# Mixture-of-experts layer after attention: two dense batches instead of one, with sorted tiles and their weights loaded ahead by SyncE

### What does this kernel compute?

```python
x = _layernorm(x + _L0_attn_ref(x, w_q, w_k, w_v, w_o))      # x: (8, 512, 128), 16 heads of 64, causal
logits = xf @ Wg + bg                                        # 8 experts
idx = jnp.argmax(softmax(logits), axis=-1)
h = gelu(jnp.einsum('th,ehi->tei', xf, W1) + b1)             # 128 -> 128 for every expert
y = jnp.einsum('tei,eih->teh', h, W2) + b2
x = _layernorm(x + take(y, idx))                             # only the chosen expert's row counts
```

### What does the change do?

Six batches are sorted (24 tiles, at most 31 with padding, 8 groups) and two are dense. The table of tiles is therefore known one batch earlier. The weight ring has 16 tiles. SyncE, no longer ScalarE, issues the weight loads: the rows and weights of the first 16 tiles, then the other rows, then the weights of all experts; the weights of groups 4 to 7 follow as the ring comes free. The dense experts stand two per round in all eight rounds, with the second layer one round later. The lines that say which batch's rows and sums a buffer holds are left out below.

```diff
-    SORTED = (B - 1) * NT
+    DENSE = (B - 2, B - 1)
+    SORTED = (B - 2) * NT
...
-    RING = 2 * NT
+    RING = 4 * NT
...
         with ExitStack() as setup:
+            w_tile = setup.enter_context(nc.sbuf_tensor("w_tile", [P, RING, WIDE], F32))
+            xs = setup.enter_context(nc.sbuf_tensor("xs", [P, WORK, ROW], F32))
...
+            def row_of(k):
+                return sp.value_load(row_i[0:1, k:k + 1], min_val=0, max_val=E * ROOM)
+
             def load_tile(n, k):
-                row = sp.value_load(row_i[0:1, k:k + 1], min_val=0, max_val=E * ROOM)
+
+                row = row_of(k)
                 sp.dma_start(xs[:, k, :], sorted_rows[bass.ds(row, P), :]).then_inc(group_loaded[n], 16)
+                sp.dma_start(w_tile[:, k % RING, :], experts[bass.ds((row >> 12) * P, P), :]).then_inc(group_loaded[n], 16)
+
+            def load_rows(n, k):
+                sp.dma_start(xs[:, k, :], sorted_rows[bass.ds(row_of(k), P), :]).then_inc(group_loaded[n], 16)
+
+            def load_weights(n, k):
+                sp.dma_start(w_tile[:, k % RING, :], experts[bass.ds((row_of(k) >> 12) * P, P), :]).then_inc(group_loaded[n], 16)
 
             sp.wait_ge(rows_known, 1)
             sp.wait_ge(rows_sent, 16 * SORTED)
-            for n in range(GROUPS):
+            for n in range(RING // NT):
                 for k in group_tiles(n):
                     load_tile(n, k)
-                if n == 1:
-                    sp.wait_ge(v_psum, B * PAIRS)
-                    sp.dma_start(w_all[:, :, :], experts[0:E * P, :].rearrange("(e p) k -> p e k", p=P)
-                                 ).then_inc(experts_loaded, 16)
-            sp.wait_ge(last_ready, 1)
-            sp.dma_start(out[SORTED * P:TILES * P, :].rearrange("(t p) c -> p t c", p=P), out_last[:, :, :]
-                         ).then_inc(last_stored, 16)
-            sp.wait_ge(last_stored, 16)
+            for n in range(RING // NT, GROUPS):
+                for k in group_tiles(n):
+                    load_rows(n, k)
+            sp.wait_ge(k_psum, B * PAIRS)
+            sp.dma_start(w_all[:, :, :], experts[0:E * P, :].rearrange("(e p) k -> p e k", p=P)).then_inc(experts_loaded, 16)
+            for n in range(RING // NT, GROUPS):
+                sp.wait_ge(y2_psum, n - RING // NT + 1)
+                sp.wait_ge(xb_ready, n - RING // NT + 1)
+                for k in group_tiles(n):
+                    load_weights(n, k)
+            for last, d in enumerate(DENSE):
+                sp.wait_ge(last_ready, last + 1)
+                sp.dma_start(out[d * S:(d + 1) * S, :].rearrange("(t p) c -> p t c", p=P), out_last[:, last, :, :]
+                             ).then_inc(last_stored, 16)
+            sp.wait_ge(last_stored, 32)
             sp.wait_ge(stored, 16 * WORK)
...
+                    if b - 1 not in DENSE:
+                        if p == 3:
+                            normalise(b - 1)
+                        if p == 6:
+                            send_rows(b - 1, (0, 1))
+                        if p == 7:
+                            send_rows(b - 1, (2, 3))
...
+            def last_rstd(last):
+                pool.wait_ge(last_step, 4 * last + 4)
+                pool.tensor_tensor(rstd_last[:, last, :], var_last[:, last, :], minus_half[:, :], ALU.pow
+                                   ).then_inc(rstd_last_ready, 1)
+
             invert_deviation(B - 1)
-            for n in range(1, GROUPS):
+            for n in range(GROUPS):
                 second_rstd(n)
-                send_out(n - 1)
-            pool.wait_ge(last_step, 4)
-            pool.tensor_tensor(rstd_last[:, :], var_last[:, :], minus_half[:, :], ALU.pow).then_inc(rstd_last_ready, 1)
-            send_out(GROUPS - 1)
+                send_out(n)
+                if n == 5:
+                    last_rstd(0)
+            last_rstd(1)
...
+            def all_first(j):
+                last, e = j // E, j % E
                 if e == 0:
                     pe.wait_ge(experts_loaded, 16)
-                    pe.wait_ge(x1T_copied, 1)
-                if e >= 2:
-                    pe.wait_ge(all_ready, e - 1)
-                pe.matmul(all_bank[e % 2][:, :], w_all[:, e, 0:C], x1T_last[:, :], start=True, stop=True).then_inc(all_psum, 1)
-
-            def spread(e):
+                    pe.wait_ge(x1T_copied, last + 1)
+                if j >= 2:
+                    pe.wait_ge(all_ready, j - 1)
+                pe.matmul(all_bank[j % 2][:, :], w_all[:, e, 0:C], x1T_last[:, last, :], start=True, stop=True
+                          ).then_inc(all_psum, 1)
+
+            def spread(j):
+                last, e = j // E, j % E
                 if e == 0:
-                    pe.wait_ge(chosenT_ready, 2)
-                if e >= 2:
-                    pe.wait_ge(masked, e - 1)
-                pe.matmul(spread_bank[e % 2][:, :], pick[:, e, :], chosenT_b[:, :], start=True, stop=True).then_inc(spread_psum, 1)
-
-            def all_second(e):
+                    pe.wait_ge(chosenT_ready, 2 * last + 2)
+                if j == 0:
+                    pe.wait_ge(r_copied, B)
+                    pe.wait_ge(logits_copied, B)
+                if j >= 2:
+                    pe.wait_ge(masked, j - 1)
+                if j == 6:
+                    pe.wait_ge(x1T_copied, 2)
+                    pe.wait_ge(chosenT_ready, 4)
+                pe.matmul(spread_bank[j % 2][:, :], pick[:, e, :], chosenT_b[:, last, :], start=True, stop=True
+                          ).then_inc(spread_psum, 1)
+
+            def all_second(j):
+                last, e = j // E, j % E
                 if e == 0:
+
+                    pe.wait_ge(last_step, 4 * last)
                     for i in range(NT):
                         t = slice(i * P, (i + 1) * P)
-                        pe.matmul(last_bank[:, t], chosenT[:, t], b2_sb[:, :], start=(i == 0), stop=False)
-                pe.wait_ge(masked, e + 1)
+                        pe.matmul(last_bank[:, t], chosenT[:, last, t], b2_sb[:, :], start=(i == 0), stop=False)
...
             transpose_rows(0)
+            outputs_of(last_g, PAIRS - 1)
+            first_layer(0)
+            transpose_last(0)
+            transpose_chosen(0)
             pe.wait_ge(o_split, B * PAIRS)
             project_out(j_bank, range(PAIRS - 1, PAIRS))
             add_inputs(j_bank, B - 1)
-            first_layer(0)
-            pe.wait_ge(y_copied, B)
-            transpose_out()
-            for n in range(1, GROUPS + 1):
+            for n in range(1, GROUPS + 2):
                 if n < GROUPS:
                     transpose_rows(n)
-                if n == 3:
-                    transpose_last()
                 if n == 4:
-                    transpose_chosen()
-                if 4 <= n < 8:
-                    all_first(2 * n - 8)
-                    all_first(2 * n - 7)
-                second_layer(n - 1)
-                if 4 <= n < 8:
-                    spread(2 * n - 8)
-                    spread(2 * n - 7)
+                    transpose_last(1)
+                    transpose_chosen(1)
+                if n <= E:
+                    all_first(2 * n - 2)
+                    all_first(2 * n - 1)
+                if n == 1:
+                    pe.wait_ge(y_copied, B)
+                    pe.wait_ge(x1T_copied, 1)
+                    pe.wait_ge(chosenT_ready, 2)
+                    transpose_out()
+                if n <= GROUPS:
+                    second_layer(n - 1)
+                if n <= E:
+                    spread(2 * n - 2)
+                    spread(2 * n - 1)
                 if n < GROUPS:
                     first_layer(n)
-                if 5 <= n < 9:
-                    all_second(2 * n - 10)
-                    all_second(2 * n - 9)
+                if n >= 2:
+                    all_second(2 * n - 4)
+                    all_second(2 * n - 3)
...
+
+            def gelu_all(j):
+                e = j % E
+                act.wait_ge(all_psum, j + 1)
+                if j >= E:
+                    act.wait_ge(last_psum, 1)
+                act.activation(h_last[:, e, :], all_bank[j % 2][:, :], ACT.Gelu, bias=w_all[:, e, 3 * C:WIDE]
                                ).then_inc(all_ready, 1)
 
...
-            def load_weights(n):
-
-                if n >= 2:
-                    act.wait_ge(y2_psum, n - 1)
-                    act.wait_ge(xb_ready, n - 1)
-                for k in group_tiles(n):
-                    row = act.value_load(row_i[0:1, k:k + 1], min_val=0, max_val=E * ROOM)
-                    act.dma_start(w_tile[:, k % RING, :], experts[bass.ds((row >> 12) * P, P), :]
-                                  ).then_inc(weights_loaded[n], 16)
-
-            act.wait_ge(rows_known, 1)
-            load_weights(0)
             copy_rows(0)
+            round_o(last_g, PAIRS - 1)
+            copy_last(0)
+            copy_chosen(0)
             copy_y(j_bank, B)
-            load_weights(1)
```

(196 more changed lines are left out.)

20 lines of the change are left out of this document (2 added, 18 removed).

### What did one profiled run look like?

How to read it: one execution, slowest core, us unless ns; L and a number is a source line. 1 busy time by engine, 2 the same in 40 slices (tenths; PEclk the granted TensorE clock), 3 DMA queues, 4 the chain that set the end, 5 groups by cost and what they waited for, 6 DMA issues and landing times.

```text
span 845.6 us, 15351 instructions
## 1 busy us (share of the span) xinstructions
PE 753.6 (89%) x5043; PEld 522.6 (62%) x5043; DVE 564.4 (67%) x1966; ACT 530.4 (63%) x1543; POOL 385.6 (46%) x695
## 2 busy tenths in 40 slices
PE   5899999999999999999999999999999986446650
PEld 3666676667666766676667666766676664434450
DVE  3677758875887588758875887588758872332243
ACT  5678757875778577858775877578757851121120
POOL 5476435463546354625462545345524550144226
PEclk9899999999999999999999999999999997676775
DMA  9994000000000000000000000000000006532111
GB/s 300 285 307 124 2 1 2 1 14 1 1 1 14 2 1 2 13 1 2 1 14 1 1 2 11 4 2 1 11 5 1 2 14 204 131 100 58 45 40 37
DMA packets 23535, 37.11 MB, mean 44 GB/s; under 512 B 2693, under 2 KB 14481, under 8 KB 23456
## 3 DMA queue, kind: packets, MB, share of 16 engines
q1 hardware_dynamic: 16400, 25.53, 10.3%
q10 hardware_dynamic: 5040, 6.90, 2.9%
q0 software_dynamic: 2016, 3.69, 1.3%
HBM read 14.99 MB, written 21.58 MB: 43 GB/s over the span
## 4 chain that ended last, share of the span: by engine, by line
PE 87%; ACTq 3%; DVE 2%; DMA 2%; issue 2%; POOL 1%; ACT 1%; POOLq 0%; SPq 0%; DVEq 0%
PE bank L523 20%; PE bank L530 19%; PE bank L538 17%; PE bank L500 9%; PE bank L502 7%; PE bank L501 7%; PE bank L724 2%; ACTq L938 2%; DMA w_tile<-in_experts 2%; ACTq L939 2%; PE bank L770 1%; PE bank L732 1%; PE bank L753 1%; POOL out L484 1%; PE bank L557 1%
## 5 line engine op out<-in xcount | busy, mean ns | idle before, releaser
L421 POOL TENSOR_SCALAR probs<-probs,rsums 128x512 f32<-128x512 f32 (+3 forms) x512 | 264.5, 532 | 347.4 <-DVE rsums L975 346.9
L811 ACT ACTIVATE probs<-bank,negmax 128x512 f32<-128x512 f32 (+3 forms) x512 | 265.9, 527 | 66.0 <-DVE negmax L969 65.5
L969 DVE CUSTOM_DVE_ANT_0 bank<-bank,mask 128x512 f32<-128x512 f32 (+3 forms) x512 | 243.1, 507 | 89.7 <-PE bank L523 89.7
L530 PE MATMUL bank<-ident,probs 128*128 128x128 f32 x1280 | 180.5, 280 | 2.7 <-POOL probs L421 2.4
L530 PEld LDWEIGHTS bank<-ident,probs 128*128 128x128 f32 x1280 | 142.9, 142 | 51.6 <-issue 26.1
L983 DVE COPY pT<-bank 128x512 f32<-128x512 f32 (+1 forms) x192 | 123.9, 645 | 75.9 <-PE bank L530 75.9
L538 PE MATMUL bank<-pT,v_sb 128*64 128x512 f32 (+3 forms) x1024 | 152.0, 439 | 0.1
L817 ACT ACTIVATE pT<-bank 128x512 f32<-128x512 f32 (+2 forms) x192 | 94.3, 491 | 76.3 <-PE bank L530 73.5
L538 PEld LDWEIGHTS bank<-pT,v_sb 128*64 128x64 f32 x1024 | 68.0, 136 | 77.3 <-issue 59.4
L523 PE MATMUL bank<-k_hi,q_lo 64*128 64x512 f32 (+3 forms) x512 | 106.2, 412 | 0.8 <-ACT probs L811 0.8
L811 ACT ACTIVATION_READ_ACCUMULATOR probs<-bank,negmax 128x1 f32 x512 | 104.3, 204 | 0.0
(11 more groups left out here) (168 smaller groups left out, 1034.3 us busy)
## 6 DMA issues: line engine op xcount, KB each, us to landing
sorted_rows<-fill SPq DMA_DIRECT2D x1, 16770.0 KB, 63.1
w_tile<-in_experts ACTq DMA_DIRECT2D x35, 192.5 KB, 2.8
xs<-sorted_rows SPq DMA_DIRECT2D x35, 64.5 KB, 2.5
xT<-in_xT SPq DMA_DIRECT2D x1, 1792.0 KB, 10.1
w_all<-in_experts SPq DMA_DIRECT2D x1, 1540.0 KB, 10.8
out<-out_sb,xs POOLq DMA_INDIRECT x35, 2.2
wv_raw<-in_wvT SPq DMA_DIRECT2D x1, 512.0 KB, 4.2
wo_raw<-in_wo SPq DMA_DIRECT2D x1, 512.0 KB, 11.3
```

Source lines behind the costliest of these rows:

```text
L421: pool.tensor_scalar(rows, rows, rsums[:, par, i, h:h + 1], 1.0, ALU.mult, ALU.mult).then_inc(normed, 1)
L530: last = pe.transpose(t_bank[t_no][:, n * P:(n + 1) * P], probs[:, par, h, at:at + P], ident[:, :])
L811: act.activation(probs[:, par, h, rows_of(i)], s_bank[slot][h][:, 0:w], ACT.Exp, scale=-1.0, bias=negmax[:, par, i, h:h + 1], accum_out=su ...
L969: dve.tensor_tensor_reduce(out=s, in0=s, in1=mask[:, S - w:S], scale=-1.0, scalar=-MASKED, op0=ALU.add, op1=ALU.min, accum_out=negmax[:, p ...
```

### How fast was the old version?

| what | value |
|---|---|
| median time | 843.54 us |
| profiled execution: time, span | 847.32 us, 845.6 us |
| busy: TensorE, VectorE, ScalarE, GpSimd | 753.6, 564.4, 530.4, 385.6 us |
| last output matmuls of attention (line 538) end | 701.8 us |
| last dense store issued by SyncE | 837.6 us |
| mean granted TensorE clock, 650 to 700 us | 0.97 |
| mean granted TensorE clock, 720 to 740 and 770 to 780 us | 0.66 and 0.51 |
| TensorE transposes of the sorted rows (line 715), after 702 us | 8.5 us for 9 groups |
| TensorE second layer of sorted tiles (line 732), after 702 us | 11.7 us for 9 groups |
| TensorE spreading of the mask (line 760) and bias (line 766), dense | 4.6 and 2.1 us for one batch |

### Did it help?

New time over old: 0.927, so faster.

The changed kernel takes 783.58 us (median of 4 runs, 782.56 to 784.79) against 845.51 us for the kernel before in the same comparison: a ratio of 0.927, with a 95% interval of 0.9245 to 0.9296. The prediction's 812 us, with 800 to 828 us, had the direction and half of the size.

The account below looks back on a forecast made before the run. TensorE was to bound the kernel after attention (up to about 702 us): about 102 us of work ending near 804 us, closing steps of 5 and 8 us giving 817, some 5 us less for a better clock: 812 us, range 800 to 828.

Parts of the forecast that it names:

- the loads of expert weights left the rounds: Rounds after attention: ScalarE issued the loads between activations, rounds took 18.8 us each; the change takes these issues off ScalarE.
- VectorE's 36.1 us of waiting for weights: Rounds of the kernel before: VectorE, adding the bias in order, sat 36.1 us waiting for loads landing 2.8 us after issue.
- TensorE becomes the limit, with about 102 us of work at the low clock: After attention: eight groups 33 us, sixteen experts 54, dense biases and transposes 9, end of attention's projection 6.
- 5 us for a better clock: Whole kernel: some 5 us less than 817 us where a busier TensorE is granted more than the low clock.
- a round's TensorE work: Each round after attention: TensorE needs 10 to 11 us, enough to hide GpSimd's work.
- GpSimd's four scatters and one power come to about 9 us a round and stay hidden: Each round: 4 x 1.4 + 1 us plus VectorE's turn between them, hidden behind TensorE's 10 to 11 us.
- The forecast of TensorE's last work: End of the rounds: TensorE, with about 102 us of work, ends near 804 us.
- The closing steps: After TensorE's end: closing sums, power and scaling 5 us before the last dense store's issue, then 8 us to the end.
- 16 tiles' weights and all rows are in place before attention ends: Before the rounds: the change has these loads in place by attention's end, near 702 us; no separate time given.
- The way to a slower kernel: Rounds: coupled in-order engines keep some 17 us each, eight rounds end at 843, kernel about 850 us; chance of slower 0.02.

### Why the prediction had the direction and missed the time

**The main cause: the loads of expert weights left the rounds. Right, with another wait than the one named.** Before, ScalarE issued four of them per round between its activations, in order: it waited for a group's second layer, issued four loads in 4.3 us, and only then copied the next rows for TensorE. Now SyncE issues them, the first sixteen tiles' from 616 us on, under the last batch's attention. With the loads put back on ScalarE, two groups ahead in a ring of eight tiles, the kernel took 832.5 us where the changed kernel takes 783.6: 49 of the 62 us. SyncE as the issuer, with the same ring of eight tiles and the first eight loaded early, gave 805.6 us, so 27 of the 49 us are the issuer and that early start, and 22 are the ring of sixteen. The prediction took VectorE's 36.1 us of waiting for weights as the sign of the cost. With the loads back on ScalarE that wait was only 8.2 us, and 49 us came back all the same: in the chain of work that ended last in that kernel ScalarE's issues hold 28 us and the landings of weights 3, and in the kernel before they hold 27 and 13.

**The two parts of the change need each other.** With one dense batch, loads by SyncE into a ring of sixteen gained 21 us at best (822.7 us). With two dense batches and the loads left on ScalarE the gain was 12.7 us. Together they gain 62.

**"TensorE becomes the limit, with about 102 us of work at the low clock": the step that failed is the size of that work.** The prediction added it up from rows of the kernel before and took off 5 us for a better clock. In the changed kernel TensorE is busy for 62.6 us from the last output matmuls of attention to its last matmul, 71.0 us later. Those rows were taken while the granted clock was 0.51 to 0.84 of 2.4 GHz (stretches of 10 us between 710 and 820 us), so much of the time the lower level of 1.2 GHz. In the changed kernel the granted clock is 1.00 from 700 to 745 us and 0.93 over the 71 us, and a round's TensorE work is 6.45 us where the prediction had 10 to 11. The clock is not all of it: the same rows added up in the changed kernel come to about 70 us, and the other 7 us down to 62.6 are rows that overlap, which such a sum counts twice. That TensorE becomes the limit is true of most of the stretch, 62.6 of 71.0 us, where it was busy for 67.0 of 122.6 before.

The low clock came from the waits that the change removes: before, TensorE was busy 5.0 of the 10 us from 720 to 730 with a granted clock of 0.66; after, 8.6 of the 10 us with 1.00. With the loads put back on ScalarE, nearly the same matmuls took 79.8 us of busy time at a mean clock of 0.76. The Trainium skill says under "What's actually happening" in "TensorE: Matmul & The Clock Gate" that the throttled state is the default and that activity releases it; the two kernels' rows agree. The stretch where TensorE idles 6.5 us in the changed kernel, with a clock of 0.68 for 16 us, agrees as well.

**"GpSimd's four scatters and one power come to about 9 us a round and stay hidden": the size nearly right, the hiding wrong in part.** The loop of four scatters, a power (one over the deviation of the next group's rows) and VectorE's scaling measured 8.2 us. TensorE needs 6.45 us and does not wait for the loop round by round; VectorE does, falls behind, and the lag is paid once when the second dense batch needs its bank, and again at the end. With two scatters of four left out, the kernel took 775.1 us, 8.5 us less. TensorE's early rounds stayed at 6.45 us, its one long wait fell from 6.5 to 2.8 us, the rounds took 5.0 us less in all, and the end 4.6 us less.

**The rounds' end.** The forecast of TensorE's last work was 804 us; its last matmul ends at 770.8 us. The work was 39 us less than the 102, attention ended 2 us earlier, and 8.4 us of idle time that the prediction did not have took part of that back: 33 us, and less the 5 us that the prediction took off for a better clock, the 28 us by which 812 missed. About a quarter of the time in the rounds, 16 of 70.7 us, is one long stretch that the prediction did not see: the dense batches share an output bank, VectorE empties it late since it stands in order behind GpSimd's loop, and TensorE waits and then works on at the lower clock.

**The closing steps: the sum right by luck.** 13 us were forecast after TensorE's last work, and 12.1 us measured (770.8 to 782.9). The two parts were off and cancel: from the last matmul's end to the issue of the last store it is 8.5 us and not 5, and from there to the end 3.6 us and not 8. In the kernel before, three scatters of GpSimd still started behind the last power and kept the span open; now none does.

**"16 tiles' weights and all rows are in place before attention ends": right, and worth more than its place in the sum.** The second dense batch is what allows it, because the table of tiles is then known one batch earlier. With SyncE's loads held back from 616 to 679 us, and nothing else changed, the kernel took 810.3 us, 26.7 us more. Nearly all of that is one wait: 47 loads in a row, 1.65 us for a tile's rows and weights and 1.1 us for rows alone, put the load of all experts' weights at 722 us, and TensorE stood still for 25.0 us until it had landed. With one dense batch and a ring of sixteen the kernel took 829.6 us, and 822.7 us with rows and weights issued in turn, where SyncE issued without a pause, 9.2 us a group. With a ring of eight tiles and two dense batches it took 805.6 us, since a group's weights can then be issued only behind a second layer that has just ended, 7.1 us before they land. With one dense batch and a ring of eight, the move to SyncE alone gave 845.6 us, which is no gain. So start and depth each carry over 20 us of the 62. ScalarE as the issuer was tried only with a ring of eight and a late start, so what the issuing engine is worth by itself stays open.

**Not seen: two microseconds in attention.** With one dense batch the table's small VectorE operations stood in the last head pair of the last batch (2.6 us of the chain from 686.89 us), and the granted clock fell to 0.86 in the 12 us after them. After the change they lie a batch earlier, the clock stays at 1.00, and attention ends at 699.8 us and not at 701.8. This is read from the two traces; no run tried it alone.

**The way to a slower kernel** was that in-order engines would keep rounds near 17 us with no load waited for. The coupling is real, in GpSimd's loop and in the shared bank, but the loop's step is 8.2 us, and TensorE waited for it once, 6.5 us in a stretch of 16.

### What carries over to other kernels?

When a wait is taken away from a stage in which TensorE was mostly idle, durations read at the low clock must not be added up as the new limit. Here a sum of 102 us became 62.6 us of busy time; take the terms from rows at the full clock, and then ask which engine is next. Loads with an address from a table cost the issuing engine 1.1 us each, so count them as a queue of their own, and look for work that makes the table known earlier even if it adds arithmetic. A second copy of the work on a shared accumulator needs its emptying placed where the in-order engine gets to it in time.

### What did the runs show of the hardware?

The issue of a load with an address read from a table took SyncE and ScalarE the same 1.1 us per tile, of which the DMA instruction itself is 0.33 us; a second load from the same table value came 0.55 us behind the first. A weight tile of 192.5 KB landed 2.5 us after SyncE's issue (median of 31), and 2.8 us after ScalarE's (median of 35). The Trainium skill gives in "DMA: Bandwidth & Descriptors", under "Anatomy of one DMA — SWDGE (gpsimd) path", a fixed part of about 2.0 us plus the bytes at 436 GB/s; for this size that is an estimate of 2.45 us, for DMAs issued another way than these, and the traces' times are close to it. GpSimd's scatter of one tile is 0.97 us and 0.30 us to the next, in the changed kernel's rounds as in the kernel before's.
